# Squares of the attention outputs made by ScalarE from the PSUM bank instead of by VectorE from SBUF

### Which function is being tuned?

```python
def step(S, inp):
    qi, ki, vi = inp
    attn = jnp.einsum('bhcd,bhed->bhce', qi, ki)
    attn = jnp.where(mask, attn, 0.0)
    intra = jnp.einsum('bhce,bhev->bhcv', attn, vi)
    inter = jnp.einsum('bhcd,bhdv->bhcv', qi, S)
    S = S + jnp.einsum('bhcd,bhcv->bhdv', ki, vi)
    return (S, intra + inter)
...
o = _fused_chunk_linear_attn(q * scale, k, v)
o = o * jax.lax.rsqrt(jnp.mean(o * o, axis=-1, keepdims=True) + RMS_EPS) * rms_w
o = o.transpose(0, 2, 1, 3).reshape(b, n, H * DV)
return o @ Wo.T
```

### What does the change do?

ScalarE reads the bank a second time and writes the squares to `o_sq`; `o_ready` is signalled by this second instruction, no longer by the copy. VectorE's multiplication goes.

```diff
@@ by_token, ScalarE
                     act.wait_ge(sem("o_done"), 4 * n + c + 1)
                     if n and c == 0:
                         act.wait_ge(sem("o_n_ready"), n)
-                    act.copy(o_sb[:, c, :], by_tokens).then_inc(sem("o_ready"), 1)
+                    act.copy(o_sb[:, c, :], by_tokens)
+                    act.activation(o_sq[:, :], by_tokens, ACT.Square).then_inc(sem("o_ready"), 1)
@@ squares, VectorE
                     dve.wait_ge(sem("o_ready"), 4 * n + i + 1)
-                    c.link(dve.tensor_tensor(o_sq[:, :], o_sb[:, i, :], o_sb[:, i, :], ALU.mult))
                     c.link(dve.tensor_reduce(ss[:, i * H:i * H + H],
                                              o_sq[:, :].rearrange("p (h d) -> p h d", h=H), AX.X, ALU.add))
```

### What does the profiler show before the change?

One profiled execution on the slowest core, in us unless ns is written; L12 is line 12 of the kernel. 1 busy time (PEld: TensorE's weight loads), 2 busy tenths in 40 slices (PEclk: granted clock), 3 DMA queues, 4 the chain that ended last, 5 costly groups with the idle time before them and its releaser, 6 DMA issues.

```text
span 1663.8 us, 33357 instructions
## 1 busy us (share of the span) xinstructions
PE 1559.0 (94%) x13184; PEld 1035.4 (62%) x13184; DVE 1192.0 (72%) x2796; ACT 903.2 (54%) x1778; POOL 811.3 (49%) x370
## 2 busy tenths in 40 slices
PE   4899999999999999973999999999999999999997
PEld 4778888888888888753455555555545555555532
DVE  3567776777767777773988788878887888868830
ACT  3545555555555555521066666666665666656664
POOL 4011111211111101002158898879887987887886
PEclk9999999999999999995589999999999999989999
DMA  6003223332232211234636666586585666757443
GB/s 128 18 19 94 82 82 82 94 82 81 73 86 76 77 55 41 79 94 116 151 77 159 152 136 152 116 197 128 120 182 120 142 154 137 178 117 163 102 84 70
DMA packets 96523, 178.63 MB, mean 107 GB/s; under 512 B 24988, under 2 KB 58832, under 8 KB 85456
## 3 DMA queue, kind: packets, MB, share of 16 engines
q1 hardware_dynamic: 83840, 102.67, 23.3%
q0 software_dynamic: 11568, 73.01, 21.7%
q10 hardware_dynamic: 960, 0.82, 0.2%
HBM read 66.37 MB, written 47.97 MB: 69 GB/s over the span
## 4 chain that ended last, share of the span: by engine, by line
PE 49%; DVE 3%; ACT 1%; DMA 0%; issue 0%; POOLq 0%; SPq 0%; ACTq 0%; DVEq 0%
PE ab L1408 16%; PE ab L1354 14%; PE ab L1323 13%; DVE part_max L1557 2%; PE ab L1382 2%; PE ab L1366 2%; PE ab L1337 1%; ACT probs L1481 1%; PE ab L1330 0%; DMA ks<-scr_hi 0%; DVE res L1594 0%; POOLq L1198 0%; SPq L1221 0%; DVE wide L1573 0%; DVE inv_rows L1579 0%
## 5 line engine op out<-in xcount | busy, mean ns | idle before, releaser
L1557 DVE TENSOR_REDUCE part_max<-ab 128x1 f32<-128x512 f32 x960 | 594.8, 682 | 130.0 <-PE ab L1323 127.8
L1481 ACT ACTIVATE probs<-ab 128x512 f32<-128x512 f32 x960 | 499.5, 602 | 289.0 <-PE ab L1408 285.0
L1531 POOL TENSOR_TENSOR prob_sum<-prob_sum,probs 128x2048 f32<-128x2048 f32 x118 | 548.8, 4651 | 55.2 <-ACT probs L1481 28.2
L1323 PE MATMUL ab<-ks,qs 96*128 96x512 f32 x960 | 405.8, 436 | 14.1 <-DMA ks<-scr_hi 11.9
L1408 PE MATMUL ab<-qs,ks 98*128 98x512 f32 x960 | 406.9, 430 | 5.0 <-ACT probs L1481 5.0
L1408 PEld LDWEIGHTS ab<-qs,ks 98*128 98x128 f32 x960 | 182.6, 192 | 225.5 <-ACT probs L1481 119.4
L1354 PE MATMUL ab<-probs,vs 128*32 128x512 f32 x1920 | 257.9, 609 | 0.0
L1323 PEld LDWEIGHTS ab<-ks,qs 96*128 96x128 f32 x960 | 191.8, 200 | 75.5 <-DVE part_max L1557 30.4
L271 POOL TENSOR_SCALAR resid<-h,res_scale,shift 128x256 f32<-128x256 f32 x64 | 35.2, 563 | 398.0 <-DVE shift L840 398.0
L120 POOL DMA_INDIRECT emb<-in_emb,index x64 | 61.5, 961 | 249.0 <-PE tb L381 233.3
L873 DVE TENSOR_TENSOR attn_t<-four,mask 128x512 f32<-128x512 f32 x128 | 82.3, 685 | 31.5 <-PE four L453 30.2
(11 more groups left out here) (178 smaller groups left out, 2557.6 us busy)
## 6 DMA issues: line engine op xcount, KB each, us to landing
probs<-probs POOLq DMA_DIRECT2D x59, 1024.0 KB, 7.1
ks<-scr_hi SPq DMA_DIRECT2D x70, 256.0 KB, 5.9
scr_hi<-hi SPq DMA_DIRECT2D x52, 256.0 KB, 3.5
scr_lo<-lo SPq DMA_DIRECT2D x52, 256.0 KB, 3.2
ks<-scr_lo SPq DMA_DIRECT2D x35, 256.0 KB, 6.4
vs<-scr_v SPq DMA_DIRECT2D x35, 256.0 KB, 7.6
scr_v<-v SPq DMA_DIRECT2D x16, 512.0 KB, 4.4
qs<-scr_hi SPq DMA_DIRECT2D x112, 64.0 KB, 7.5
```

The source lines that it names most:

```text
L1323: pe.matmul(max_bank[i % 3][:, :], qs[g % 3][0:ROWS, qt * P:qt * P + P], ks[slot[load_of[g][qt // QB]]][0:ROWS, j * 512:j * 512 + 512], st ...
L1481: act.activation(probs[:, kt % RING, j * 512:j * 512 + 512], score_bank[i % 3][:, :], ACT.Exp, scale=SCALE).then_inc(sem("unit_emptied"), 1)
L1531: pool.tensor_tensor(acc, other, probs[:, kt % RING, :], ALU.add)\
L1557: dve.tensor_reduce(part_max[:, r % 2, qt, j:j + 1], max_bank[i % 3][:, :], AX.X, ALU.max)\
```

### How long did it take before?

| what | value |
|---|---|
| time, median of 3 runs | 1662.44 us (1657.91 to 1665.35) |
| the profiled execution's own time, and its span | 1665.5 us, 1663.8 us |
| mean granted TensorE clock | 0.953 of full speed |
| busy: TensorE, VectorE, ScalarE, GpSimd | 1559.0, 1192.0, 903.2, 811.3 us |
| the copy by ScalarE (L689) | 64 times, 371 ns each |
| the squares by VectorE (L887) | 64 times, 444 ns each |
| the sums by VectorE (L888) | 64 times, 420 ns each |
| ScalarE's activation-table loads (L628) | 1, of 1283 ns |

### Did it help?

New time over old: 1.0042, so close to no change.

| | before | after |
|---|---|---|
| median of 12 runs each | 1664.01 us (1657.91 to 1669.14) | 1671.05 us (1665.07 to 1674.14) |
| ratio, 95% interval | | 1.0042 (1.0026 to 1.0057) |
| profiled execution's span | 1663.8 us | 1670.2 us |
| mean granted TensorE clock | 0.953 | 0.953 |
| busy VectorE / ScalarE | 1192.0 / 903.2 us | 1164.4 / 920.9 us |

What follows compares the result with a forecast made beforehand. The prediction took TensorE to bound the token stage, busy 656.5 of 696.2 us. Its terms, 4.5 + 2.7 - 4, gave about +3 us on 1662.4; it predicted 1664 us, range 1655 to 1674.

Steps and rivals of the forecast that it cites:

- The sum: Token stage: 4.5 us after first chunks plus 2.7 after third chunks, less 4 credited: about +3 us on 1662.4.
- the half per cent thought likeliest: Whole kernel: time within 0.5% of before, chance 0.75; faster by more had 0.09, slower by more 0.16.
- The first exposed place: TensorE's scores after a block's first chunk already wait for o_ready, so all 0.28 us count, 15 or 16 times: 4.5 us.
- The second, after the third chunk: TensorE's scores after a block's third chunk: margin 0.11 us, so 0.17 us of the later o_ready exposed, 2.7 us.
- The second and fourth chunks: After these chunks TensorE has longer work in between, so the later o_ready was counted as costing nothing.
- The credit for VectorE: 64 multiplications, some 28 us, leave VectorE's queue; 4 us credited from TensorE's 6.5 us wait for the low parts.
- No table switch: ScalarE's square needs no table switch; a switch, chance 4%, would cost two 1.28 us loads per chunk, 164 us.

### Why was the prediction right, and which term was off?

The time fell inside the forecast. The sum said some 3 us more, on 1662.4; the forecast was 1664 us, 1.4 us less than that sum; measured were 1671.05 us, 7.0 us more than before (4.3 to 9.5), within the half per cent thought likeliest. The mechanism of the cost was right, and a gain that was set against it was not there. Half a per cent is 8.3 us, inside the interval of the measured cost, so that it was not exceeded is partly luck.

**Main cause.** TensorE may not begin the next chunk's scores before ScalarE has left the bank that they share, and the change lets ScalarE leave it one square later. Of the square's 0.40 us, 0.28 are new time, since it overlaps the copy. After the first chunk of a block all of it reaches TensorE (0.27 us longer from scores to scores, median of the blocks), after the third 0.18 us. The first place costs this in 14 of the 16 blocks and the third in 15: 3.8 + 2.7 = 6.5 us, against 7.0 measured. Adding such a second read to the kernel before, with VectorE's multiplication left in, cost as much within the noise, 0.43% or 7.1 us, and adding one more square to the change raised its cost from 7.0 to 20.3 us.

**The first exposed place, after the first chunk, forecast 4.5 us.** The argument was that the scores' weight load already followed the copy by 0.22 us there, so that the whole 0.28 us would be exposed, 15 or 16 times. It held for 14 blocks: 14 x 0.27 = 3.8 us. In the last two the load did not wait for ScalarE. In a kernel that makes the square behind the signal this stretch was back at that of the kernel before, so here it is the signal alone.

**The second, after the third chunk, forecast 2.7 us.** The copy's end and the load's start left a margin of 0.11 us, so 0.17 us were to be exposed. Measured were 0.18 us, 2.7 us in all. The reason given was not the only one. With the square behind the signal, the third chunk still lost 0.44 us one stretch later, because the scaling of a normalised block stands next in ScalarE's queue and TensorE needs it soon after the scores. That kernel holds the queue 0.19 us longer than the change does, so 0.25 us is an estimate for the change's own queue. The signal and the queue are two limits at nearly the same time; lifting the first bares the second. With the change undone in the first and third chunks every stretch was back at that of the kernel before.

**The second and fourth chunks, forecast nothing.** Right: 0.01 and 0.04 us. After the fourth, ScalarE waits for TensorE before its next projection; in one turn its idle time there fell from 0.67 to 0.38 us and took the square in.

**The credit for VectorE, forecast 4 us back.** This is the term that failed. TensorE's wait for the low parts did fall, from 6.5 to 2.9 us, as forecast; but that wait is followed by another within the same turn. TensorE reached the transposes of the next normalised block sooner and waited there for ScalarE's scaling: that wait rose by 4.7 us. Taking the multiplications away with nothing in their place moved the time by -1.2 us (-4.3 to 1.8) and no stretch by over 0.01 us, with 4.6 us less of the one wait and 4.1 us more of the other. At equal granted clock the estimate is -1.1 us, so little or nothing of the credit was real. Without it the forecast's own terms add up to 7.2 us; that this is so near 7.0 is partly luck, as it counts two blocks too many.

**No table switch, forecast at 96%.** The kernel after still has one load of activation tables, 1283 ns, in the whole run, so the square needed no load of its own beside the exponential. The Trainium skill's page "ScalarE: Activation LUTs", section "Table sets: the hidden batching unit", says that cheap functions sit in every set. It names relu, copy, identity and abs there, not the square; the trace agrees with the rule for the square too.

Left open: two kernels, with the change undone in one or in two of the four chunks, ran at a lower granted clock (0.9523 and 0.9535, against 0.9548 before). That accounts for most of the 3 us by which their times lie above what their stretches between scores explain, but no run shows why the clock was lower.

### What carries over to other kernels?

Work that is moved to a less busy engine should be judged by what it is put in front of: here 0.28 us ahead of a signal and ahead of the next item in the queue cost 7 us, on an engine that is idle nearly half the time. A wait that shrinks counts only up to the next wait of the same engine, so before crediting it, read on along the bounding engine to the next gate and ask whether its releaser moves too. Where a loop has the same handover several times per turn, measure each place on its own: two of four here had the slack to take the work in for nothing.

### What did the runs show of the hardware that was not expected?

The square of 128x256 took 0.40 us read from the PSUM bank and 0.42 us from SBUF. What cost more was the wait for the engine's own copy ahead of the read from SBUF: from the copy's start to what followed the square it was 0.73 us with that wait, and 0.54 us without it, with the second read straight from the bank. From the copy's start to the square's it was 0.41 and 0.26 us. The Trainium skill's page "ScalarE: Activation LUTs", section "What ACT_TABLE_LOAD costs", gives 186 ns + 0.833 ns per column for an activation with immediate scale and bias; the kernel gives the square neither. An estimate from it is 399 ns for 256 columns; the trace agrees for the read from the bank (median 399 ns).

The reason for TensorE's wait could not be tried, since all kernels kept the bank to one engine at a time. The Trainium skill's page "PSUM — Partial Sum Buffer", section "Terms", says that two engines on one bank and quadrant at once are an error; no run here shows it.
